# In the first hop of a graph filter, VectorE adds the right sides of seven products in PSUM, not of two

**Profiler page.** One profiled execution on the slowest core, in us unless ns is written; L12 is line 12 of the kernel. 1 busy time (PEld: TensorE's weight loads), 2 busy tenths in 40 slices (PEclk: granted clock), 3 DMA queues, 4 the chain that ended last, 5 costly groups with the idle time before them and its releaser, 6 DMA issues.

```text
span 963.5 us, 13451 instructions
## 1 busy us (share of the span) xinstructions
PE 957.2 (99%) x4272; PEld 790.3 (82%) x4272; DVE 780.2 (81%) x1315; ACT 631.7 (66%) x1071; POOL 616.0 (64%) x418
## 2 busy tenths in 40 slices
PE   8999999999999999999999999999999999999998
PEld 7888888888888888888888888888888888888887
DVE  7889698868868887887679779888997678789875
ACT  6899887876777776655565655656555565655552
POOL 3344599989999989733466286676855472293340
PEclk9999999999999999999999999999999999999999
DMA  7999977847644775942343226556542224224433
GB/s 204 285 262 286 276 282 283 319 161 261 250 171 145 288 262 223 368 152 92 105 153 132 88 90 221 213 184 247 182 154 95 102 88 153 88 101 170 150 126 132
DMA packets 58023, 181.70 MB, mean 189 GB/s; under 512 B 5984, under 2 KB 6240, under 8 KB 55392
## 3 DMA queue, kind: packets, MB, share of 16 engines
q1 hardware_dynamic: 48736, 155.67, 47.5%
q10 hardware_dynamic: 9216, 25.17, 6.7%
HBM read 136.77 MB, written 44.04 MB: 188 GB/s over the span
## 4 chain that ended last, share of the span: by engine, by line
PE 91%; POOL 4%; issue 2%; DVE 1%; DMA 1%; ACT 0%; SPq 0%; POOLq 0%; DVEq 0%; ACTq 0%
PE ps_proj L888 27%; PE ps_proj L889 27%; PE ps_proj L890 27%; PE ps_proj L812 3%; PE ps_proj L810 3%; PE ps_proj L811 3%; POOL a_raw L730 2%; PE ps_turn L793 1%; POOL u_blocks L730 1%; POOL r_sum L756 1%; DVE u_blocks L1163 1%; PE ps_proj L832 1%; DMA a_raw<-panels 0%; DVE a_lo L1126 0%; DMA u_blocks<-weight 0%
## 5 line engine op out<-in xcount | busy, mean ns | idle before, releaser
L888 PE MATMUL ps_proj<-r_ring,a_hi 128*128 128x512 f32 x1248 | 485.9, 389 | 0.5 <-DVE a_lo L1126 0.3
L889 PE MATMUL ps_proj<-r_ring,a_hi 128*128 128x512 f32 x1248 | 485.5, 389 | 0.0
L890 PE MATMUL ps_proj<-r_ring,a_lo 128*128 128x512 f32 x1248 | 485.5, 389 | 0.0
L1163 DVE TENSOR_TENSOR u_blocks<-u_blocks,ps_proj 128x512 f32<-128x512 f32 x468 | 307.2, 684 | 112.2 <-PE ps_proj L890 111.6
L966 ACT ACTIVATE a_hi<-a_raw 128x1024 fp32r<-128x1024 f32 x138 | 146.6, 1062 | 263.2 <-PE ps_proj L890 260.4
L756 POOL TENSOR_TENSOR r_sum<-u_blocks 128x512 f32<-128x512 f32 x172 | 237.1, 1399 | 108.8 <-ACT r_ring L1003 108.2
L888 PEld LDWEIGHTS ps_proj<-r_ring,a_hi 128*128 128x128 f32 x1248 | 234.2, 188 | 50.8 <-DVE r_ring L1141 1.1
L890 PEld LDWEIGHTS ps_proj<-r_ring,a_lo 128*128 128x128 f32 x1248 | 234.2, 188 | 48.6
L889 PEld LDWEIGHTS ps_proj<-r_ring,a_hi 128*128 128x128 f32 x1248 | 234.2, 188 | 48.5
L1141 DVE TENSOR_TENSOR r_ring<-ps_turn,r_ring 128x512 fp32r<-128x512 f32 x308 | 197.7, 682 | 5.5 <-ACT r_ring L1003 5.5
L1126 DVE TENSOR_TENSOR a_lo<-a_raw,a_hi 128x1024 fp32r<-128x1024 f32 x105 | 141.5, 1347 | 21.9 <-ACT a_hi L966 21.9
(11 more groups left out here) (56 smaller groups left out, 593.3 us busy)
## 6 DMA issues: line engine op xcount, KB each, us to landing
a_raw<-panels SPq DMA_DIRECT2D x96, 512.0 KB, 3.6
a_raw<-a_sums SPq DMA_DIRECT2D x64, 512.0 KB, 3.2
y_spill<-a_raw SPq DMA_DIRECT2D x32, 512.0 KB, 4.4
u_blocks<-panels SPq DMA_DIRECT2D x32, 512.0 KB, 5.3
u_blocks<-y_spill SPq DMA_DIRECT2D x16, 1024.0 KB, 6.1
a_sums<-a_raw ACTq DMA_DIRECT2D x21, 512.0 KB, 4.2
a_raw<-x_units SPq DMA_DIRECT2D x32, 256.0 KB, 3.8
out<-u_blocks ACTq DMA_DIRECT2D x32, 256.0 KB, 2.3
```

Source lines behind the costliest of these rows:

```text
L888: nc.tensor.matmul(bank, hi, u_lo, start=j == 0 and not more, stop=False, skip_group_check=more)
L889: nc.tensor.matmul(bank, hi, u_hi, start=False, stop=False, skip_group_check=more)
L890: last = nc.tensor.matmul(bank, lo, u_hi, start=False, stop=j == QB - 1, skip_group_check=more)
L1163: last = nc.vector.tensor_tensor(to, to, ps_hop[e % QB], ALU.add if into[b] > 0 else ALU.subtract)
```

**Starting point.**

- median of three runs: 966.51 us
- the profiled execution's own time: 965.28 us
- its span: 963.5 us
- TensorE matmul busy: 957.2 us, 99%
- VectorE busy: 780.2 us, 81%
- ScalarE busy: 631.7 us, 66%
- GpSimd busy: 616.0 us, 64%
- TensorE granted clock: 1.0 in the whole span

**Reference program.**

```python
def _chebyshev(adj, x, order):
    def step(carry, _):
        nxt = jnp.einsum('ij,bjc->bic', adj, carry)
        return (nxt, nxt)
    _, xs = lax.scan(step, x, None, length=order)
    return jnp.moveaxis(xs, 0, -1)

h = jnp.maximum(_layernorm(x, axis=-1), 0.0)
parts = [h[..., None], _chebyshev(adj, h, 3), _chebyshev(adj, h, 3)]
y = jnp.einsum('bnik,iok->bno', jnp.concatenate(parts, axis=3), weight)
return x + y
```

**Change tried.** Products 2, 3, 6, 20 and 25 of the first hop join 5 and 7 in the list. Each has a right side of two blocks. GpSimd's 20 adds for them are left out; VectorE makes 20 adds, and ScalarE copies a block to PSUM instead of the sum.

```diff
-R_BY_VECTOR = (5, 7)
+R_BY_VECTOR = (2, 3, 5, 6, 7, 20, 25)
```

**Forecast.** The prediction took TensorE to bound the first hop: +2.0 us of waits for products 2 and 3, less 0.3 us from GpSimd's relief, made +1.7 us. It forecast 968.0 us, range 966.0 to 969.8 us.

**Effect.** The edit hardly moved the run time (+0.19%).

The changed kernel takes 967.03 us (median of 20 runs, 966.25 to 968.85). The kernel before, run on the same chips, takes 965.05 us (median of 20, 964.51 to 968.41). The ratio is 1.0019, 95% interval 1.0012 to 1.0026: slower by 1.2 to 2.5 us. Single runs of either kernel fall into two groups some 2 us apart, and no run shows why. The three runs shown ahead of the prediction had a median 1.5 us above that of the twenty. The fastest runs, 964.51 and 966.25 us, differ by 1.74 us, the medians by 1.98 us.

The account below looks back on a forecast made before the run.

Parts of the forecast that it names:

- VectorE's step: First hop, products 1 and 2 running, 120 to 160 us: two adds lengthen VectorE's step from 4.72 to 5.9 us.
- Two waits of about 1.0 us each: First hop: TensorE waits about 1.0 us for product 2's late right row and an estimated 1.0 us for product 3's.
- 0.7 us to spare: Product 2's right row: wanted at 133.2 us, ready at about 132.5 us before the change.
- Products 6, 20 and 25 fit: First hop: 6 and 20 prepared while results go to one target, 25 after such a stretch; their adds should fit.
- The strongest other way: First hop: GpSimd's relief swallows VectorE's adds, product 2 starts on time; about 965.9 us, no separate chance given.
- 0.3 us given back by GpSimd: First hop, 240 to 280 us: 20 fewer GpSimd adds recover at most about 0.3 us of TensorE's idle time.
- The forecast of 968.0 us: Whole kernel: 968.0 us, range 966.0 to 969.8; chances faster 0.10, within 0.2% 0.50, slower 0.40.
- the sum of +1.7 us: Whole kernel: +2.0 us of TensorE waiting for products 2 and 3, less 0.3 us from GpSimd's relief.

**Why the prediction was right.**

**The main cause.** The change adds work to VectorE in the one stretch of the hop where it had no room. While products 1 and 2 run, every half result is gathered into two blocks, and VectorE was 95% busy from 120 to 160 us. With two adds a step its queue takes 5.92 us where TensorE's step, 24 matmuls, takes 5.45 us. The right rows of products 2 and 3 come late, and TensorE waits 1.08 us at 133.7 us and 1.04 us at 145.6 us. All waits of the hop together grew by 1.99 us, the medians of the two kernels differ by 1.98 us, and the ratio of 1.0019 (interval 1.0012 to 1.0026) is 1.8 us. With products 2 and 3 given back to GpSimd and the other three new ones left with VectorE, both waits were gone and the kernel took 965.46 us, against 965.27 us for the kernel before beside it. With the adds of 2 and 3 cut to 64 columns, all copies and handovers kept, they were gone too (965.02 us). Both times are within the noise of the kernel before; it is the waits that show the cause.

**VectorE's step.** The prediction forecast 5.9 us for a step with adds, from 4.72 us and 1.2 us for a pair. The trace shows 5.92 us and 1.19 us. One add lasts 690 ns and one of 64 columns 223 ns, but a pair of full adds holds the queue for 1.19 us, less than two durations; it is this figure, not 2 x 690 ns, that a busy queue adds up. The Trainium skill (VectorE: DVE Perf Modes, "The TRN2 errata") gives (N + 151) / 0.96 ns for a float32 add of N columns, and states it for 512 and 2048 columns. That is 691 ns at 512, and 224 ns as an estimate at 64; the trace agrees with both. The Trainium skill (Perfetto Trace Analysis, "Optimizing Scalar/DVE Operations") says that the write acknowledgement, a part of an instruction's profiled time, overlaps with the next instruction. The 1.19 us for a pair agrees.

**Two waits of about 1.0 us each.** They were forecast from the time when a row is wanted (two steps after the row before) and the time when it would be ready, with 0.7 us to spare. They measured 1.08 and 1.04 us. The second is as long as the first because VectorE never catches up between them: two of its steps take 11.84 us and two of TensorE's 10.9 us, and the two waiting loads came 11.82 and 11.83 us after the load that waited before. With product 3's adds alone the wait was 0.56 us, with product 2's alone 1.09 us and none for product 3; with both, 2.12 us.

**Products 6, 20 and 25 fit.** The prediction said so because results there go to one block, or did until just before. With only these three added, no wait of TensorE in the hop is new.

**The strongest other way did not come.** It was that GpSimd's waits had set VectorE back, so that its relief would swallow the adds. VectorE's wait of 0.58 us before 127.57 us did go, and GpSimd was busy 28.52 us from 120 to 160 us where it was 39.08 us. VectorE was then busy for all 40 us and still late.

**0.3 us given back by GpSimd: this term was wrong.** The prediction led TensorE's 0.28 us of idle time between 240 and 280 us back to late left sums by GpSimd (sums of blocks of adj), and expected 20 adds fewer to bring them forward. A weight load near 280 us waited 0.70 us for such a sum before and 0.66 us after. The step that failed is the place of the relief: none of the 20 adds lies where those sums are made. In the kernel before, GpSimd made the adds of products 2 and 3 between 123.78 and 136.3 us, those of product 6 from 165.64 us, and those of 20 and 25 from 316.83 us on. Between them and the late sums GpSimd comes to a stop, in both kernels, until ScalarE has read its buffer (before, then after):

```profile
210.50 1.30 POOL L756 TENSOR_TENSOR r_sum<-u_blocks 128x512 f32<-128x512 f32 x1 [2.89 <-ACT r_ring L1003]
```

```profile
212.01 1.30 POOL L756 TENSOR_TENSOR r_sum<-u_blocks 128x512 f32<-128x512 f32 x1 [2.10 <-ACT r_ring L1003]
```

From there it works past the wait at 280 us without another wait, and does the same work in both. GpSimd's busy time from the end of TensorE's step near 214 us to the load that waits near 280 us, in the kernel before and then after (stretch, its length, busy time and instructions of GpSimd, clock, DMA):

```profile
213.49:279.44 65.95, 64.82 (x35) 1.00 0.65 232
```

```profile
215.01:280.96 65.95, 64.82 (x35) 1.00 0.65 232
```

The chain that ends in the wait at 280 us begins, in both kernels, at that end of TensorE's step: ScalarE and VectorE then split the next left tile, its slot is free, and a new tile is loaded. In the kernel after:

```profile
215.01 0.24 PE ps_proj L890
215.27 1.07 ACT a_hi L966
216.37 1.24 DVE a_lo L1126
217.62 0.33 SPq L638
218.00 4.63 DMA a_raw<-panels
222.72 2.41 POOL a_raw L730
...
279.68 1.24 DVE a_lo L1126
280.96 0.50 PE ps_proj L888
```

From 222.72 us to 277.62 us the chain runs through GpSimd's work almost alone, so GpSimd does set this wait. Work that it finishes ahead of that step gains nothing after it; what relief within those 55 us would be worth, no run shows. Elsewhere in the hop the relief turned into waiting. GpSimd is busy 251.1 us of the stretch from 106 to 400 us, and was 276.4 us. Its waits for transfers in that stretch, in the kernel after:

```profile
POOL a_raw L730 <- DMA a_raw<-panels: 16.0, 8, 5.1
POOL u_blocks L730 <- DMA u_blocks<-panels: 8.6, 3, 7.3
POOL u_blocks L730 <- DMA a_raw<-panels: 8.0, 2, 7.4
POOL a_raw L730 <- DMA u_blocks<-panels: 5.8, 2, 4.7
```

They sum to 38.4 us; in the kernel before the same four were 1.4, 7.3, 0.4 and 1.8 us, 10.9 us. So 25 us of relief became 27 us of waiting.

**The time.** The forecast of 968.0 us lies 1.0 us above the 967.03 us measured. The base it started from, a median of three runs, was 1.46 us above the median of twenty, and the sum of +1.7 us was somewhat low against the +1.98 us between the medians (+1.8 us by the ratio). That the sum came so near is in part luck: the gain of 0.3 us that it took off did not come, and counted by when TensorE reaches the load that waits near 246 us after the one near 122 us (125.85 us later, and 123.95 us before the change), the two waits cost 1.9 us, not 2.0 us.

**What to carry to other kernels.**

An engine with free time on average can be full where the work lands: compare its queue's time for one step of the pipeline (start of a recurring instruction to the next) with the step of the engine that bounds, in that very stretch, and add the new work as it lies in the queue, not by the duration of single instructions. A queue slower than the step uses up what time there is to spare and then passes its backlog on, so two such changes next to each other cost more than the sum of each alone. Relief of an engine that was nearly always busy gained nothing here, because it lay outside the stretch between that engine's last wait and its late result: see where the work that is taken away lies before counting it as a gain.

**What the runs showed that was not expected.**

The busy share of an engine did not tell whether it bounds. GpSimd was busy 94% of the stretch from 106 to 400 us before (276.4 of 294 us), and with 25 us of its work gone from there the waits that lead back to it (0.70 us near 280 us, 0.30 us near 246 us) measured 0.66 and 0.29 us, because the work went from other places. Between 120 and 160 us VectorE was busy 38.67 of 40 us with the narrow adds, and no load waited in the stretch but the one at 122.43 us, which also waits in the kernel before; with product 2's adds alone it was busy 38.93 of 40 us, hardly more, and TensorE waited 1.09 us. What told them apart was the step: 4.98 us with the narrow adds and 5.92 us with full ones, against TensorE's 5.45 us.
